# Conditioned local attention on one core: other order at both ends, and the second key half behind query bank 1 in the loop

## The chip, the cores and the metric

The kernel runs on one core of one Trainium2 chip. A core has five engines that run side by side and meet only at semaphores: TensorE (PE in the rows; PEld is its weight load), VectorE (DVE), ScalarE (ACT), GpSimd (POOL) and SyncE (SP, which issues DMAs). The metric is the device time of one execution in microseconds; lower is better.

## What is computed

Two sequences of 1024 tokens with 256 channels, 16 heads of 64. Each token attends to four keys only: one made from the conditioning vector, and those of its left neighbour, itself and its right neighbour. Values are the same projections as the keys, but for the conditioning one. Cut to what matters:

```python
q = (x @ WQ_w + WQ_b).reshape(Bx, Lx, nh, d)
k = (x @ WK_w + WK_b).reshape(Bx, Lx, nh, d)
ak = (ax @ WK_w + WK_b).reshape(Bx, 1, nh, d)
av = (ax @ WV_w + WV_b).reshape(Bx, 1, nh, d)
pad_k = jnp.pad(k, ((0, 0), (1, 1), (0, 0), (0, 0)))
k_shift = jnp.stack([pad_k[:, t:Lx + t] for t in range(3)], axis=3)
K = jnp.concatenate([akb, k_shift], axis=3)
V = jnp.concatenate([avb, k_shift], axis=3)
scores = jnp.einsum('blhd,blhjd->blhj', q, K) / jnp.sqrt(jnp.float32(d))
alphas = jax.nn.softmax(scores, axis=-1)
att = jnp.einsum('blhj,blhjd->blhd', alphas, V).reshape(Bx, Lx, nh * d)
return x + att @ WO_w + WO_b
```

## The kernel before, in words

The 2048 tokens are 16 tiles of 128 (NT = 16). Each engine has a program of its own, written out by hand, and walks a loop over steps; the order of instructions in a program is the order on that engine, and semaphores hold an instruction until what it needs is there. Every matmul operand is split into a rounded high part and a rest (hi, lo), so each product is three matmuls (function three, lines 667 to 669 of before).

Of tile t, PE makes keys (key, two halves of 512 columns into banks 3 and 4, twelve matmuls), queries (query, three banks 0 to 2 of 384, 384 and 256 or 288 columns; each bank is seeded with the bias by ACT first, seed_q, L351), later turns the attention sum (turn, eight transposes, L802), turns the stack of probabilities (turn_alpha, one transpose, L808), and projects (project, two halves of twelve matmuls into bank 7, seeded with x by ACT, seed_out, L383; the second half ends with a stack matmul for the conditioning value and the biases, L825).

ACT copies keys out of their bank (keep_key, L343), seeds, weighs 14 of 48 head slices of the shifted keys (weigh, L367, one small copy per head; POOL does the other 34), rounds the turned attention (high, at_hi, L406), copies the probability stack (high_stack L389, keep_alpha L395), makes the exponential (L399) and takes the projected tile to y (L493). In two of its steps it also rounds the next group of x (high_x, L333).

DVE multiplies queries with the three shifted keys (multiply, L546, one per query bank), reduces to scores (L589), makes the softmax (L600 to L617) and the low parts of the turned attention (low, at_lo, L552: one half before the score reduce, one after the maximum). It waits in low for ACT's high, and PE's turn_alpha waits for low's second half, since both use the same bank. POOL weighs and adds (L306, L310, L319). SP moves keys by one token between partitions with DMAs and stores the output.

In PE's loop body i (L843 on) the order is: query bank 2 of tile i, turn of tile i-2, second half projection of tile i-3, query bank 0 of tile i+1, keys of tile i+3, first half projection of tile i-2, turn_alpha of tile i-1, query bank 1 of tile i+1. In ACT's body i: seed of bank 2, keep_alpha, second half of keep_key of tile i+2, four weightings, high_stack, seed of bank 0 of tile i+1, high of tile i-2, four weightings, y, six weightings, seed_out, seed of bank 1, exponential, first half of keep_key of tile i+3. Bodies 1 and 2 differ: there PE also makes the conditioning values (key_and_condition) and the matrix M (make_m) that the stack matmul uses, which ACT copies to m_ext.

At the start 14 matmuls on zeros clear the query banks while weights load. At the end DVE alone weighs tile 15 with ACT's help (L650 to L657) and PE projects tiles 14 and 15.

Of the kernel before, what the change touches and what calls it, by code (L numbers as in the profile page):

```python
# [12 lines left out]
def program(nc, x, xt, cols, wq, wqt, bq, wk, bk, wv, wo, bo, out):  # L13
# [3 lines left out]
    P = 128  # L17
# [5 lines left out]
    CENTRE = 1  # L23
    RING = 4
    HALF = 512
    CLEARS = 14
    SCALE = float(D) ** -0.5
    SA = B * H
    GROUP = 4
# [29 lines left out]
    with ExitStack() as ctx:  # L59
# [101 lines left out]
        a_const = at_ps[1][:, AT + KC * SA:AT + (KC + 1) * SA]  # L161

        def out_bank(t):
            return q_ps[0] if t == NT - 1 else out_ps

        def scores_of(t):
            base = SCORE + (t // TB) * H
# [10 lines left out]
        @block.sync  # L178
        def _(sp):
            def load_xt(g):  # L180
                if g >= 2:
                    sp.wait_ge(s_xthi, g - 1)
                    if g == 2:
                        sp.wait_ge(s_xlo0, 1)
                        sp.wait_ge(s_xlo1, 1)
                    else:
                        sp.wait_ge(s_xtlo, g - 2)
                sp.dma_start(xt_raw[:, g % 2, :, :, :], xt_pieces[:, 2 * g:2 * g + 2, :, :]).then_inc(s_xt[g % 2], 16)

            def load_x(g):  # L190
                after(sp, s_seed, (g - 1) * GROUP)
                if g == 1:
                    sp.wait_ge(s_m, 1)
                sp.dma_start(x_raw[:, g % 2, :, :], x_groups[:, g * GROUP:(g + 1) * GROUP, :]).then_inc(s_x[g % 2], 16)

            sp.dma_start(xt_raw[:, 0, 0, :, :], xt_pieces[:, 0, :, :]).then_inc(s_xt0, 16)
            for c in range(KC):
                sp.dma_start(wk_raw[:, c, :], wk[c * P:(c + 1) * P, :]).then_inc(s_wk[c], 16)
            for c in range(KC):
                sp.dma_start(wq_raw[:, c, :], wq[c * P:(c + 1) * P, :]).then_inc(s_wq[c], 16)  # L200
            sp.dma_start(bias[:, 0:E], row(bq).broadcast_to([P, E])).then_inc(s_bq, 16)
            sp.dma_start(xt_raw[:, 0, 1, :, :], xt_pieces[:, 1, :, :]).then_inc(s_xt[0], 16)
            sp.dma_start(wq_t, wqt.rearrange("p (k c) -> p k c", k=EC)).then_inc(s_wqt, 16)
            load_xt(1)

            def load_wo(n):
                sp.dma_start(wo_raw[:, n * EC // 2:(n + 1) * EC // 2, :],
                             wo[:, n * EC // 2 * C:(n + 1) * EC // 2 * C].rearrange("p (k c) -> p k c", c=C)
                             ).then_inc(s_wo[n], 16)

            def ends(j):

                here, before = j % RING, (j - 1) % RING
                if j < NT:
                    sp.wait_ge(s_ksb, 2 * (j + 1))
                if j > 0:
                    edge = j % TB == 0
                    of = nbk_row[:, :] if edge else keys[0:1, here, CENTRE, :]
                    if edge:
                        sp.wait_ge(s_nbk, 1)  # L220
                    sp.dma_start(keys[P - 1:P, before, 2, :], of).then_inc(s_up[(j - 1) % 3], 16)
                if j < NT:
                    edge = j % TB == 0
                    of = nbk_row[:, :] if edge else keys[P - 1:P, before, CENTRE, :]
                    if j == 0:
                        sp.wait_ge(s_nbk, 1)
                    sp.dma_start(keys[0:1, here, 0, :], of).then_inc(s_down[j % 3], 16)

            def shift(j):
                here = j % RING  # L230
                for a, b in ((0, ROWS), (ROWS, P - 1)):
                    sp.dma_start(keys[a + 1:b + 1, here, 0, :], keys[a:b, here, CENTRE, :]).then_inc(s_shift[j % 3], 16)
                    if j >= 2:
                        sp.dma_start(keys[a:b, here, 2, :], keys[a + 1:b + 1, here, CENTRE, :]).then_inc(s_shift[j % 3], 16)

            ends(0)
            shift(0)
            ends(1)
            shift(1)
            sp.dma_start(wv_raw, wv.rearrange("(k p) e -> p k e", p=P)).then_inc(s_wv, 16)  # L240
            load_wo(0)
            for i in range(NT + 3):
                if i + 2 <= NT:
                    ends(i + 2)
                if i + 2 < NT:
                    shift(i + 2)
                if i == 0:
                    load_wo(1)
                    load_x(0)
                if i == 2:  # L250
                    load_x(1)
                if i % GROUP == 0 and 2 <= i // GROUP + 2 < NG:
                    load_xt(i // GROUP + 2)
                if 0 <= i - 3 < NT:
                    t = i - 3
                    sp.wait_ge(s_y, t + 1)
                    sp.dma_start(out_tiles[t * P:(t + 1) * P, :], y[:, t % 2, :]).then_inc(s_out[t % 2], 16)
                    if t % GROUP == GROUP - 1 and 2 <= (t + 1) // GROUP + 1 < NG:
                        load_x((t + 1) // GROUP + 1)
            for s in s_out:  # L260
                sp.wait_ge(s, 16 * NT // 2)
# [60 lines left out]

        @block.scalar
        def _(act):
            act.dma_start(col[:, :], cols).then_inc(s_col, 16)
            act.dma_start(nbk_row[:, :], row(bk)).then_inc(s_bkrow, 16)
            act.dma_start(bo_row[BO:BO + 1, :], row(bo)).then_inc(s_bo, 16)
# [46 lines left out]
            def seed_out(t):  # L374
                act.wait_ge(s_x[(t // GROUP) % 2], 16 * (t // GROUP // 2 + 1))
                if t == 0:
                    act.wait_ge(s_msb, 2 * B)
                    act.wait_ge(s_mlo, B)
                if t == NT - 1:
                    act.wait_ge(s_qk, NQ * NT)  # L380
                else:
                    after(act, s_y, t)
                act.activation(out_bank(t)[:, 0:C], x_raw[:, (t // GROUP) % 2, t % GROUP, :], ACT.Copy).then_inc(s_seed, 1)  # L383
# [8 lines left out]
            def keep_alpha(t):  # L392
                act.wait_ge(s_alt, t + 1)
                after(act, s_p2, t - 2)
                act.activation(alpha_t[:, t % 3, :], at_ps[1][0:MR, 0:P], ACT.Copy).then_inc(s_altsb, 1)  # L395
# [66 lines left out]
            for i in range(1, NT + 3):  # L462
                if i < NT:
                    if i == 1:
                        act.wait_ge(s_abias, 1)
                    seed_q(i, 2)
                if i == NT:
                    high_stack(NT - 1)
                if 0 <= i - 2 < NT - 1:
                    keep_alpha(i - 2)  # L470
                if i > 2 and i + 2 < NT:
                    keep_key(i + 2, 1)
                weigh(i - 1, 0, 4)
                if i < NT:
                    high_stack(i - 1)
                if i + 1 < NT:
                    seed_q(i + 1, 0)
# [5 lines left out]
                if i <= 2:  # L483
                    high_wo(i - 1)
                    keep_key(i + 2, 0)
                    keep_key(i + 2, 1)
                weigh(i - 1, 4, 8)
                if 0 <= i - 3 < NT:
                    t = i - 3
                    act.wait_ge(s_p2, t + 1)  # L490
                    if t >= 2:
                        act.wait_ge(s_out[t % 2], 16 * (t // 2))
                    act.activation(y[:, t % 2, :], out_bank(t)[:, 0:C], ACT.Copy).then_inc(s_y, 1)  # L493
                if i == NT:
                    seed_out(NT - 2)
                    seed_out(NT - 1)
                weigh(i - 1, 8, ACT_HEADS)
                if i % GROUP == 0 and 2 <= i // GROUP + 1 < NG:
                    high_x(i // GROUP + 1)
                if i == 2:  # L500
# [6 lines left out]
                                           ACT.Copy).then_inc(s_msb, 1)  # L507
                if 0 <= i - 2 < NT - 2:
                    seed_out(i - 2)
                if i + 1 < NT:  # L510
                    seed_q(i + 1, 1)
                if i < NT and i != 2:
# [5 lines left out]
        def _(dve):  # L518
# [126 lines left out]
            for n in range(2):  # L645
# [2 lines left out]
                           for v, slot in ((weighted, t % 2), (keys, t % RING)))  # L648
                a = alpha[:, t % 2, S0:S0 + 2 * H].rearrange("p (s h) -> p s h", h=H)[:, :, heads]
                dve.tensor_tensor(now, of, a.unsqueeze(3).broadcast_to([P, 2, H // 2, D]), ALU.mult).then_inc(s_lastw, 1)  # L650
            for n in range(2):
                now = weighted[:, t % 2, :, n * HALF:(n + 1) * HALF]
                dve.wait_ge(s_lastw, n + 1)
# [1 line left out]
                dve.wait_ge(s_last01, n + 1)  # L655
                dve.wait_ge(s_lastatt, (n + 1) * H // 2)
                dve.tensor_tensor(now[:, 0, :], now[:, 0, :], now[:, 2, :], ALU.add).then_inc(s_lastsum, 1)  # L657
                if n == 0:
                    low(NT - 2, 0)
                    low(NT - 2, 1)  # L660
            low(NT - 1, 0)
            low(NT - 1, 1)

# [1 line left out]
        def _(pe):  # L665
# [177 lines left out]
            for i in range(1, NT + 1):  # L843
# [13 lines left out]
                    project(i - 3, 1)  # L857
                if i + 1 < NT:
                    query(i + 1, 0)
                if i > 1 and i + 3 < NT:  # L860
                    key(i + 3)
                if 1 <= i - 2 < NT - 2:
                    project(i - 2, 0)
                if i < NT:
                    turn_alpha(i - 1)
                if i + 1 < NT:
                    query(i + 1, 1)


            turn(NT - 1, 0)  # L870
            turn_alpha(NT - 1)
            project(NT - 2, 0)
            turn(NT - 1, 1)
            project(NT - 2, 1)
            project(NT - 1, 0)
            project(NT - 1, 1)

# [37 lines left out]
```

## Time and profile before

| | us |
|---|---|
| median of three runs | 196.48 |
| the three runs | 196.2, 196.48, 355.71 |
| profiled execution, its own time | 197.57 |
| its span | 195.4 |
| mean granted TensorE clock, share of full | 0.982 |

The span runs from the first to the last instruction of the profiled execution; its own time holds what lies around the span as well. Times in rows are counted from the start of the span.

### The profile page before, as it was taken

To read this page: it belongs to the slowest core of one execution; us is meant where nothing else is said; L and a number is where in the kernel's file an instruction comes from. 1 tells how busy PE (TensorE), PEld (TensorE's weight loads), DVE (VectorE), ACT (ScalarE), POOL (GpSimd) and SP (SyncE) were. 2 spreads that over 40 slices of the span, in tenths; PEclk is the share of its full clock that TensorE was granted. 3 is DMA by queue.
4 is the path that set the end of the run, shared out by engine and by line. 5 is a ranking of instruction groups with operands and counts; after the bars stand their busy time and mean duration, and the time that the engine had idled before them with its cause. 6 is when DMAs were issued, how large, how long until landed. Compare 5 with 4: busy or idle time off the path is not lost.

```text
span 195.4 us, 3595 instructions
## 1 busy us (share of the span) xinstructions
PE 182.3 (93%) x1145; PEld 165.5 (85%) x1145; DVE 162.5 (83%) x209; ACT 140.1 (72%) x440; POOL 147.6 (76%) x79
## 2 busy tenths in 40 slices
PE   7999999889999999999999999999999979696694
PEld 5799588778799999999999999999998968585684
DVE  0743988679849699999898999999999899999940
ACT  3764337557797698959696989687878887684950
POOL 2912009799983989999999999998999999998100
PEclk9999999978999999999999999999999999997999
DMA  5998867870648065614771707074708080000001
GB/s 159 422 412 225 263 245 231 307 216 3 180 143 238 5 187 164 198 47 140 207 213 38 215 28 223 24 215 134 220 28 239 2 241 3 27 2 27 30 0 54
DMA packets 11270, 29.09 MB, mean 149 GB/s; under 512 B 2706, under 2 KB 4755, under 8 KB 11124
## 3 DMA queue, kind: packets, MB, share of 16 engines
q1 hardware_dynamic: 10788, 27.81, 46.3%
q10 hardware_dynamic: 464, 1.06, 1.9%
q8 instruction: 9, 0.15, 0.3%
q14 instruction: 9, 0.07, 0.1%
HBM read 9.99 MB, written 2.10 MB: 62 GB/s over the span
## 4 chain that ended last, share of the span: by engine, by line
PE 77%; DVE 13%; ACT 5%; issue 2%; POOL 0%; ACTq 0%; DVEq 0%; POOLq 0%
PE bank L667 20%; PE bank L669 19%; PE bank L668 19%; PE bank L802 6%; DVE bank L589 5%; DVE qk L546 4%; PE bank L831 3%; ACT weighted L367 3%; PE bank L734 3%; DVE at_lo L552 2%; PE bank L758 2%; PE bank L784 2%; PE bank L825 1%; DVE inv L611 1%; ACT bank L351 1%
## 5 line engine op out<-in xcount | busy, mean ns | idle before, releaser
L306 POOL TENSOR_TENSOR weighted<-keys,alpha 128x2176 f32<-128x2176 f32 x15 | 59.5, 3969 | 13.7 <-DVE alpha L617 13.7
L546 DVE TENSOR_TENSOR qk<-bank,keys 128x1152 f32<-128x1152 f32 (+1 forms) x45 | 52.9, 1219 | 7.0 <-PE bank L669 5.8
L367 ACT ACTIVATE weighted<-keys,alpha 128x64 f32<-128x64 f32 x226 | 58.6, 339 | 0.0
L589 DVE TENSOR_REDUCE bank<-qk 128x48 f32<-128x3072 f32 x16 | 53.6, 3352 | 0.1
L667 PE MATMUL bank<-wo_hi,at_hi 128*128 128x256 f32 x128 | 37.9, 296 | 4.7 <-ACT bank L383 4.7
L319 POOL TENSOR_TENSOR weighted<-weighted 128x1024 f32<-128x1024 f32 x15 | 36.0, 2399 | 7.9 <-ACT weighted L367 7.3
L668 PE MATMUL bank<-wo_hi,at_lo 128*128 128x256 f32 x128 | 36.2, 283 | 0.0
L669 PE MATMUL bank<-wo_lo,at_hi 128*128 128x256 f32 x128 | 36.1, 282 | 0.0
L310 POOL TENSOR_TENSOR weighted<-weighted 128x1024 f32<-128x1024 f32 x15 | 36.1, 2404 | 0.0
L667 PE MATMUL bank<-wq_hi,xt_hi 128*128 128x384 f32 (+3 forms) x98 | 33.3, 340 | 1.7 <-ACT bank L351 1.6
L669 PE MATMUL bank<-wq_lo,xt_hi 128*128 128x384 f32 (+3 forms) x98 | 31.8, 325 | 0.0
L668 PE MATMUL bank<-wq_hi,xt_lo 128*128 128x384 f32 (+3 forms) x98 | 31.7, 323 | 0.0
L351 ACT ACTIVATE bank<-bias 128x384 f32<-128x384 f32 (+2 forms) x48 | 21.9, 458 | 13.0 <-DVE alpha L617 9.7
L667 PEld LDWEIGHTS bank<-wo_hi,at_hi 128*128 128x128 f32 x128 | 24.4, 191 | 5.9 <-issue 5.4
L667 PE MATMUL bank<-wk_hi,xt_hi 128*128 128x512 f32 x60 | 24.9, 415 | 0.0
L668 PEld LDWEIGHTS bank<-wo_hi,at_lo 128*128 128x128 f32 x128 | 24.5, 192 | 0.4
L669 PEld LDWEIGHTS bank<-wo_lo,at_hi 128*128 128x128 f32 x128 | 24.5, 191 | 0.0
L343 ACT ACTIVATE keys<-bank 128x512 f32<-128x512 f32 x32 | 18.9, 593 | 7.0 <-PE bank L669 7.0
L668 PE MATMUL bank<-wk_hi,xt_lo 128*128 128x512 f32 x60 | 23.8, 396 | 0.0
L669 PE MATMUL bank<-wk_lo,xt_hi 128*128 128x512 f32 x60 | 23.7, 395 | 0.0
L552 DVE TENSOR_TENSOR at_lo<-bank,at_hi 128x512 fp32r<-128x512 f32 x32 | 21.7, 681 | 0.8 <-ACT at_hi L406 0.8
L667 PEld LDWEIGHTS bank<-wq_hi,xt_hi 128*128 128x128 f32 x98 | 18.7, 191 | 3.4 <-ACT bank L351 2.7
(89 smaller groups left out, 280.4 us busy)
## 6 DMA issues: line engine op xcount, KB each, us to landing
keys<-keys SPq DMA_DIRECT2D x30, 448.0 KB, 4.3
x_raw<-in_x SPq DMA_DIRECT2D x4, 512.0 KB, 4.8
out<-y SPq DMA_DIRECT2D x16, 128.0 KB, 2.4
keys<-keys SPq DMA_DIRECT2D x30, 60.0 KB, 4.2
xt_raw<-in_xt SPq DMA_DIRECT2D x3, 512.0 KB, 5.7
keys<-in_wqt SPq DMA_DIRECT2D x1, 1028.0 KB, 9.6
weighted<-in_wk SPq DMA_DIRECT2D x2, 512.0 KB, 5.0
weighted<-in_wq SPq DMA_DIRECT2D x2, 512.0 KB, 6.6
```

What stands on the lines that cost most here:

```text
L306: pool.tensor_tensor(now.rearrange("p (h d) -> p h d", d=D), of.rearrange("p (h d) -> p h d", d=D), a, ALU.mult).then_inc(s_wm, 1)
L310: pool.tensor_tensor(weighted[:, t % 2, 0, :], weighted[:, t % 2, 0, :], weighted[:, t % 2, 1, :], ALU.add).then_inc(s_w01, 1)
L319: pool.tensor_tensor(weighted[:, t % 2, 0, :], weighted[:, t % 2, 0, :], weighted[:, t % 2, 2, :], ALU.add).then_inc(s_att, 1)
L343: act.activation(keys[:, j % RING, CENTRE, n * HALF:(n + 1) * HALF], k_ps[n][:, :], ACT.Copy).then_inc(s_ksb, 1)
L351: act.activation(q_ps[n][:, 0:c1 - c0], bias[:, c0:c1], ACT.Copy).then_inc(s_qbias, 1)
L367: ins = act.activation(weighted[:, t % 2, 2, c0:c0 + D], keys[:, t % RING, 2, c0:c0 + D], ACT.Copy, scale=alpha[:, t % 2, S0 + k:S0 + k + 1])
L546: dve.tensor_tensor(qk[:, :, c0:c1], q, keys[:, t % RING, :, c0:c1], ALU.mult).then_inc(s_qk, 1)
L552: dve.tensor_tensor(at_lo[:, t % 2, half, :], at_ps[n][:, :].rearrange("p (k t) -> p k t", t=P), at_hi[:, t % 2, half, :].bitcast(F32), AL ...
L589: dve.tensor_reduce(s[:, 1:, :], qk[:, :, :].rearrange("p s (h d) -> p s h d", d=D), AX_X, ALU.add).then_inc(s_score, 1)
L667: pe.matmul(out_ap, hi, w_hi, start=first, stop=False, skip_group_check=True)
L668: pe.matmul(out_ap, lo, w_hi, start=False, stop=False, skip_group_check=True)
L669: return pe.matmul(out_ap, hi, w_lo, start=False, stop=last, skip_group_check=True)
```

## The change

The edits at the ends: one clearing matmul fewer; the first half of wk is loaded from ACT's queue instead of SP's; in step 1 ACT weighs tile 0 between the two key copies of tile 3; tile 14 is projected into query bank 1 instead of the output bank, both last seeds are made at the end of body 15, and the last projections, roundings and weightings are reordered. The edit in the loop: from body 3 on, PE makes the second half of the keys of tile i+3 behind query bank 1 of tile i+1, at the end of the body; in body 2 both halves of tile 5 go there.

```diff
-    CLEARS = 14
+    CLEARS = 13
...
         def out_bank(t):
-            return q_ps[0] if t == NT - 1 else out_ps
+            return {NT - 1: q_ps[0], NT - 2: q_ps[1]}.get(t, out_ps)
...
-            for c in range(KC):
-                sp.dma_start(wk_raw[:, c, :], wk[c * P:(c + 1) * P, :]).then_inc(s_wk[c], 16)
+            sp.dma_start(wk_raw[:, 1, :], wk[P:2 * P, :]).then_inc(s_wk[1], 16)
...
         def _(act):
+            act.dma_start(wk_raw[:, 0, :], wk[0:P, :]).then_inc(s_wk[0], 16)
             act.dma_start(col[:, :], cols).then_inc(s_col, 16)
...
-                if t == NT - 1:
+                if t >= NT - 2:
                     act.wait_ge(s_qk, NQ * NT)
...
+                if 0 <= i - 2 < NT - 1:
+                    keep_alpha(i - 2)
                 if i == NT:
                     high_stack(NT - 1)
-                if 0 <= i - 2 < NT - 1:
-                    keep_alpha(i - 2)
                 if i > 2 and i + 2 < NT:
                     keep_key(i + 2, 1)
-                weigh(i - 1, 0, 4)
                 if i < NT:
+                    weigh(i - 1, 0, 4)
                     high_stack(i - 1)
...
                 if i <= 2:
                     high_wo(i - 1)
                     keep_key(i + 2, 0)
+                    if i == 1:
+                        weigh(0, 4, ACT_HEADS)
                     keep_key(i + 2, 1)
-                weigh(i - 1, 4, 8)
+                if i == NT:
+                    weigh(i - 1, 0, 4)
+                elif i != 1:
+                    weigh(i - 1, 4, 8)
...
-                if i == NT:
-                    seed_out(NT - 2)
-                    seed_out(NT - 1)
-                weigh(i - 1, 8, ACT_HEADS)
+                if i != 1:
+                    weigh(i - 1, 8, ACT_HEADS)
...
+                if i == NT - 1:
+                    seed_out(NT - 2)
+                    seed_out(NT - 1)
                 if i + 1 < NT:
                     seed_q(i + 1, 1)
...
                 dve.tensor_tensor(now, of, a.unsqueeze(3).broadcast_to([P, 2, H // 2, D]), ALU.mult).then_inc(s_lastw, 1)
+                if n == 0:
+                    low(NT - 2, 0)
+                    low(NT - 2, 1)
...
                 dve.tensor_tensor(now[:, 0, :], now[:, 0, :], now[:, 2, :], ALU.add).then_inc(s_lastsum, 1)
-                if n == 0:
-                    low(NT - 2, 0)
-                    low(NT - 2, 1)
...
                     query(i + 1, 0)
-                if i > 1 and i + 3 < NT:
-                    key(i + 3)
+                if i > 2 and i + 3 < NT:
+                    key(i + 3, 0)
                 if 1 <= i - 2 < NT - 2:
                     project(i - 2, 0)
                 if i < NT:
                     turn_alpha(i - 1)
                 if i + 1 < NT:
                     query(i + 1, 1)
+                if i == 2:
+                    key(5)
+                elif i > 2 and i + 3 < NT:
+                    key(i + 3, 1)
...
+            project(NT - 2, 0)
+            project(NT - 2, 1)
             turn(NT - 1, 0)
             turn_alpha(NT - 1)
-            project(NT - 2, 0)
             turn(NT - 1, 1)
-            project(NT - 2, 1)
             project(NT - 1, 0)
             project(NT - 1, 1)
```

The order on PE in the loop, at the end of body 3 and the start of body 4, before. bank6 takes the turned stack, bank1 and bank2 are query banks of tile 4, bank5 takes the first half of the turn.

```order
L808 MATMUL bank6<-ident,stack 96x128 [waits s_lo1,s_stlo]
L667 MATMUL bank1<-wq_hi,xt_hi 128x384 [waits s_qbias]
L668 MATMUL bank1<-wq_hi,xt_lo 128x384
L669 MATMUL bank1<-wq_lo,xt_hi 128x384
L667 MATMUL bank1<-wq_hi,xt_hi 128x384
L668 MATMUL bank1<-wq_hi,xt_lo 128x384
L669 MATMUL bank1<-wq_lo,xt_hi 128x384
L667 MATMUL bank2<-wq_hi,xt_hi 128x288 [waits s_qbias]
```

Bank 2 follows bank 1 directly. The same place now; bank4 is the second key half, and the line numbers of the functions are six higher.

```order
L814 MATMUL bank6<-ident,stack 96x128 [waits s_lo1,s_stlo]
L673 MATMUL bank1<-wq_hi,xt_hi 128x384 [waits s_qbias]
L674 MATMUL bank1<-wq_hi,xt_lo 128x384
L675 MATMUL bank1<-wq_lo,xt_hi 128x384
L673 MATMUL bank1<-wq_hi,xt_hi 128x384
L674 MATMUL bank1<-wq_hi,xt_lo 128x384
L675 MATMUL bank1<-wq_lo,xt_hi 128x384
L673 MATMUL bank4<-wk_hi,xt_hi 128x512 [waits s_ksb,s_xtlo]
```

The six matmuls of the second key half now stand between bank 1 and bank 2; before they stood ahead of the projection in front of L808.

The order on ACT in body 1, before: from the rounding of wo to the exponential (L399).

```order
L447 ACTIVATE wo_hi<-wo_raw 128x1024
L343 ACTIVATE keys<-bank 128x512 x2
L367 ACTIVATE weighted<-keys,alpha 128x64 x10
L351 ACTIVATE bank<-bias 128x384
L399 ACTIVATE bank<-bank 128x64
```

Both key copies stood ahead of the ten weightings. The same place now:

```order
L447 ACTIVATE wo_hi<-wo_raw 128x1024
L343 ACTIVATE keys<-bank 128x512
L367 ACTIVATE weighted<-keys,alpha 128x64 x10
L343 ACTIVATE keys<-bank 128x512
L351 ACTIVATE bank<-bias 128x384
L399 ACTIVATE bank<-bank 128x64
```

The weightings moved between the two key copies; the exponential is still behind all of them.

The order on DVE at the end, behind the last probabilities, before:

```order
L650 TENSOR_TENSOR weighted<-keys,alpha 128x2x512 x2
L654 TENSOR_TENSOR weighted<-weighted 128x512
L657 TENSOR_TENSOR weighted<-weighted 128x512
L552 TENSOR_TENSOR at_lo<-bank,at_hi 128x512 x2
L654 TENSOR_TENSOR weighted<-weighted 128x512
L657 TENSOR_TENSOR weighted<-weighted 128x512
L552 TENSOR_TENSOR at_lo<-bank,at_hi 128x512 x2
```

The low parts of tile 14 are the first pair of L552. The same place now:

```order
L656 TENSOR_TENSOR weighted<-keys,alpha 128x2x512
L558 TENSOR_TENSOR at_lo<-bank,at_hi 128x512 x2
L656 TENSOR_TENSOR weighted<-keys,alpha 128x2x512
L663 TENSOR_TENSOR weighted<-weighted 128x512
L666 TENSOR_TENSOR weighted<-weighted 128x512
L663 TENSOR_TENSOR weighted<-weighted 128x512
L666 TENSOR_TENSOR weighted<-weighted 128x512
L558 TENSOR_TENSOR at_lo<-bank,at_hi 128x512 x2
```

That pair moved up behind the first weighting.

## Rows read from the trace of the kernel before

**Rows 1.** The page: busy time (share of the span), and granted clock by slices.
```profile
PE 182.3 (93%) x1145; PEld 165.5 (85%) x1145; DVE 162.5 (83%) x209; ACT 140.1 (72%) x440; POOL 147.6 (76%) x79
...
PEclk9999999978999999999999999999999999997999
```
**Rows 2.** Windows: length, busy us of each engine (instructions), granted clock, DMA.
```profile
57.65:154.00 96.35, 96.35 (x645) 91.00 (x644) 91.73 (x112) 78.60 (x258) 87.33 (x40) 1.00 0.49 140
```
**Rows 3.** Timeline of PE: start, us, engine, line, operation, out<-in [idle <-releaser].
```profile
91.17 0.40 PE L667 MATMUL bank<-wk_hi,xt_hi 128*128 128x512 f32 x1
...
93.96 0.28 PE L667 MATMUL bank<-wo_hi,at_hi 128*128 128x256 f32 x1
...
95.38 0.27 PE L808 MATMUL bank<-ident,stack 128*96 128x128 f32 x1
...
96.55 0.29 PE L667 MATMUL bank<-wq_hi,xt_hi 128*128 128x288 f32 x1
...
170.87 0.28 PE L808 MATMUL bank<-ident,stack 128*96 128x128 f32 x1 [0.65 <-DVE at_lo L552]
```
**Rows 4.** Timeline of DVE: at_lo subtracts of steps 4, 13, 14 and the end.
```profile
74.43 0.68 DVE L552 TENSOR_TENSOR at_lo<-bank,at_hi 128x512 fp32r<-128x512 f32 x1
...
160.95 0.68 DVE L552 TENSOR_TENSOR at_lo<-bank,at_hi 128x512 fp32r<-128x512 f32 x1
...
165.66 0.68 DVE L552 TENSOR_TENSOR at_lo<-bank,at_hi 128x512 fp32r<-128x512 f32 x1
...
170.05 0.68 DVE L552 TENSOR_TENSOR at_lo<-bank,at_hi 128x512 fp32r<-128x512 f32 x1
...
189.03 0.69 DVE L552 TENSOR_TENSOR at_lo<-bank,at_hi 128x512 fp32r<-128x512 f32 x1 [0.78 <-ACT at_hi L406]
```
**Rows 5.** Timeline of ACT: one loop step from 134.48, two more rows.
```profile
72.82 1.05 ACT L333 ACTIVATE xt_hi<-xt_raw 128x1024 fp32r<-128x1024 f32 x1
...
134.48 0.59 ACT L343 ACTIVATE keys<-bank 128x512 f32<-128x512 f32 x1
...
136.45 1.07 ACT L406 ACTIVATE at_hi<-bank 128x512 fp32r<-128x512 f32 x2
...
140.19 0.36 ACT L383 ACTIVATE bank<-x_raw 128x256 f32<-128x256 f32 x1
...
188.39 0.60 ACT L406 ACTIVATE at_hi<-bank 128x512 fp32r<-128x512 f32 x1 [0.90 <-PE bank L802]
```
**Rows 6.** Timeline of PE, ACT and DVE in step 1.
```profile
35.94 0.39 PE L669 MATMUL bank<-wk_lo,xt_hi 128*128 128x512 f32 x1
...
36.42 0.60 ACT L343 ACTIVATE keys<-bank 128x512 f32<-128x512 f32 x1 [2.58 <-PE bank L669]
...
39.92 0.23 DVE L609 TENSOR_REDUCE total<-bank 128x16 f32<-128x64 f32 x1 [2.54 <-ACT bank L399]
```
**Rows 7.** Timeline of ACT and PE: seed of the output bank, first projection matmul.
```profile
168.07 0.37 ACT L383 ACTIVATE bank<-x_raw 128x256 f32<-128x256 f32 x1
...
168.59 0.36 PE L667 MATMUL bank<-wo_hi,at_hi 128*128 128x256 f32 x1 [1.21 <-ACT bank L383]
```
**Rows 8.** Timeline of PE at the start.
```profile
1.31 6.31 PE L831 MATMUL bank<-at_hi 128*128 128x512 f32 x14 [1.31 <-POOL at_hi L265]
```
**Rows 9.** Timeline of PE and ACT: bodies 1 and 2, and the longest hole.
```profile
39.83 0.44 PE L667 MATMUL bank<-wq_hi,xt_hi 128*128 128x384 f32 x1 [1.45 <-ACT bank L351]
...
51.59 0.44 PE L667 MATMUL bank<-wq_hi,xt_hi 128*128 128x384 f32 x1
...
54.08 0.48 ACT L351 ACTIVATE bank<-bias 128x384 f32<-128x384 f32 x1
...
177.71 0.35 PE L667 MATMUL bank<-wo_hi,at_hi 128*128 128x256 f32 x1 [2.26 <-ACT bank L383]
```
**Rows 10.** Timeline of PE at the end: the last turn and the last matmul.
```profile
187.70 0.66 PE L802 MATMUL bank<-ident,weighted 128*128 128x128 f32 x4 [0.34 <-DVE weighted L657]
...
192.53 0.28 PE L825 MATMUL bank<-m_ext,alpha_t 96*128 96x256 f32 x1
```

## The prediction

> **What bounds the kernel now.** I read the page first, then the windows, then the timeline of one engine at a time. On the page TensorE (PE) is busy 93% of a span of 195.4 us [rows 1]. The windows say where: from 57.65 to 154 us PE is busy 96.35 of 96.35 us at full granted clock, VectorE (DVE) 91.73, ScalarE (ACT) 78.60 [rows 2]. So the loop is PE's as long as there are keys to make.
>
> I call a step by the tile i whose scores DVE makes, and measure steps by DVE's second at_lo subtract. It starts at 74.43 in step 4 and at 160.95 in step 13: 86.52 us, nine times 9.61, PE's own step. From step 13 to step 14, at 170.05, it takes only 9.10: without keys, DVE sets the pace [rows 4]. A PE that never stands in the loop gains nothing from another order. What the order can do is make it stand.
>
> **The change, the loop.** Before, both halves of a tile's keys stand ahead of L808, PE's transpose of the probability stack; now the second half stands between query bank 1 and query bank 2, behind L808. No work is added on PE. But ACT's order in the loop is as it was: its copy of the second key half (L343) comes early in its step, and behind it stand four weighting copies, the stack copy, a query seed and then the two at_hi copies (L406), for which DVE's first at_lo subtract waits. Before, that key half is long done when ACT comes to it; now ACT has to wait for it, and the wait closes a ring. I add it up from one L808 to the next:
> - L808 to the end of the six bank 1 matmuls, where bank 2 started and the key half now starts: 95.38 to 96.55, 1.17 [rows 3].
> - First to last of the six key matmuls: twelve were issued from 91.17 to 93.96, a pitch of 0.233, so five pitches, 1.16 [rows 3]. Start of the last one to ACT's copy of the bank: 35.94 to 36.42, 0.48, with some slack 0.50 [rows 6].
> - ACT from the key copy to the first at_hi copy: 134.48 to 136.45, 1.97 [rows 5].
> - The at_hi copy to the at_lo subtract that waits for it: 188.39 to 189.03, 0.64 [rows 4, 5].
> - First to second at_lo subtract, the score reduce between them: 165.66 to 170.05, 4.39 [rows 4].
> - Second at_lo subtract to the L808 that waits for it: 170.05 to 170.87, 0.82 [rows 3, 4].
>
> The sum is 10.65 us against PE's 9.61: each step loses 1.04. In that step DVE stands about 1.0 us for at_hi, and PE about 1.0 us in front of the projection and L808.
>
> A second ring runs through the seed of the output bank, which the projection ahead of L808 needs: 2.83 to ACT's key copy (the first two items), 5.71 from there to the seed (134.48 to 140.19) [rows 5], 0.52 from the seed to the projection (168.07 to 168.59) [rows 7], and 1.42 for its twelve matmuls (93.96 to 95.38) [rows 3]. That is 10.48, just below the first ring. In the two steps in which ACT also rounds a group of x (L333, 1.05 busy, of which 0.95 shifts what follows [rows 5]) the ring is 11.43: 0.78 more, twice.
>
> Steps 4 to 13 then take 9 x 10.65 + 2 x 0.78 = 97.4 instead of 86.5: **+10.9**. From below this term is 0 (PE's 9.61 stays the bound); from above, with 0.1 per step more for reactions, +12. After step 13 the steps are DVE's again, so nothing is given back there.
>
> Does ACT really hold what is behind a waiting copy? In step 1 DVE's sum waited 2.54 us for the exponential (L399), which stood on ACT behind the late key copy at 36.42 and ten weightings [rows 6]. The Trainium skill ("TensorE: Matmul & The Clock Gate", Architectural detail: the array is 16× 32×32, not 1× 128×128) says that only PE's queue may pull weight loads ahead, and that ACT and DVE serve theirs strictly in order. By that rule the ring holds at 10.65; if ACT could pass a waiting copy the step would stay at 9.61. The row agrees with the rule.
>
> **The change, the start.** One of 14 clearing matmuls goes: 6.31 us for 14, 0.45 each [rows 8]. The first half of wk leaves from ACT's queue, which saves its place behind xt on SP; the three small loads now stand behind it there. Later waits for the weights can take some of the gain back: between -0.45 and +0.2, and I take -0.3.
>
> In step 1 ACT's ten weightings move from behind the copy of tile 3's second key half into the 2.58 us in which ACT waits for it [rows 6]. DVE's sum at 39.92 loses its wait of 2.54 but for the exponential itself, some 0.3 by my estimate; with the start it stands 2.5 earlier. POOL's last add of tile 0 and PE's turn move with it. PE's hole of 1.45 us before 39.83, and the low clock (7 and 8 tenths in the slices from 39 to 49 us) that came behind it, should go too [rows 1, 9]. Query bank 0 of tile 3, which starts at 51.59 behind make_m, I then find at 47.9 [rows 9].
>
> In step 2 part of that is given back. The keys of tile 5 filled PE between that bank and L808 while ACT copied m_ext and seeded; now they stand behind bank 1, whose seed at 54.08 comes only 3.45 earlier, as ACT's m_ext copies follow make_m [rows 9]. PE stands from 49.05 to about 51.15, 2.1 us. Then 1.14 for bank 1, 2.79 for the keys and 0.80 for bank 2 lead to 55.9; the turn, two half projections, a query bank, a key half and another half projection put step 3's L808 at about 63.7, and 9.83 later (10.65 less 0.82) step 4's second subtract at 73.5: 0.9 earlier than 74.43. But the clock may fall after that hole. Behind holes of 1.45 and 2.26 us it did (7 tenths in the slice from 176 to 181 us is the second); behind one of 1.21 it did not [rows 1, 7, 9]. The lost share of those slices is 1.0 to 2.5 us. 2.1 lies nearest to 2.26, so I take the fall at 1.7: step 4 stands at **+0.8**, bounds -2 and +2.
>
> **The change, the end.** High and low parts of tile 14 no longer stand behind ACT's first eight weightings and DVE's first four operations; the projection of tile 14 goes to query bank 1 and fills PE ahead of the last turn. Before, PE issued three half projections and two stack matmuls between that turn at 187.70 and the last stack matmul at 192.53 [rows 10]; one half projection and one stack matmul (1.42 and 0.12) now stand ahead of it. The last turn comes no earlier: DVE's last add still waits for ACT's sixteenth weighting, and the turn a little for the copy of the stack. I get **-1.3**, bounds -1.7 and 0. ACT's two extra seeds (0.37 each) sit where ACT waits for the last subtract anyway and cost nothing; without that cover 0.7.
>
> **Sum.** +0.8 + 10.9 - 1.3 = +10.4. The profiled execution took 197.57 us (195.4 and 2.2 around it), so 208.0 by it; the median of the runs, 196.48, is 1.1 lower, and I forecast 206.9.
>
> **Rivals.** (a) Not slower: PE's 9.61 stays the loop's bound. It does if the ring is at most 9.61, that is if the stretch from the key copy to the at_lo subtract (1.97 and 0.64) were 1.04 shorter. Then the loop term is 0 and the sum -0.5, or -2.2 without the clock fall: 194.3 to 196.0. For it: ACT is busy only 78.60 of 96.35. Against it: in ACT's order nothing behind the key copy may go ahead of it. (b) Half: reactions are shorter than in my rows, step 10.1, loop +5.5: 201.5. (c) PE's new holes of 1.0 us let the clock fall. At half clock bank 1 and the key half take 2.5 us longer on the ring; in every step that is 232, in one of three 215. Against it: a hole of 1.21 was followed by no fall [rows 1, 7]. [...]
>
> **How the numbers follow.** My forecast 0.78 (its own range 203.5 to 211), (a) 0.10, (b) 0.06, (c) 0.06. The range for 8 in 10 is 200.5 to 211.5. Within 2% of 196.48 is 192.6 to 200.4, about what a measurement of this kernel can tell from no change: (a) lies there but for a small part. Faster 0.03, same 0.10, slower 0.87.
>
> **What would show it.** In the loop: L808 every 10.6 us instead of 9.61; ACT's key copy with an idle time of over 1 us put down to PE; the first at_lo subtract waiting for at_hi; PE idle in front of L808 or of the projection. In step 1 no 2.54 us wait of the sum; in step 2 a hole of 2 us ahead of query bank 1. At the end, one half projection less behind the last turn. I am wrong if PE still fills the loop, or if the granted clock is low in it.

## The result and the profile after

The changed kernel takes 209.26 us (median of 4 runs, 207.73 to 209.31) against 196.44 for the kernel before in the same session: a ratio of 1.061, 95% interval 1.058 to 1.065. That is slower, as predicted, 2.4 above the predicted 206.9 and inside the range. The profiled execution took 209.31 us with a span of 207.2; before, 197.57 and 195.4. Ratios here leave disturbed runs out, medians do not, so the two need not agree to the last tenth; the profiled executions of e2_loop_only and e5_both_rings, told below, were disturbed ones, and only steps of theirs at full granted clock are read.

The page after, which answers to [rows 1]: busy time, then TensorE's granted clock in 40 slices of 5.2 us.

```profile
PE 185.2 (89%) x1144; PEld 163.5 (79%) x1144; DVE 164.5 (79%) x209; ACT 139.6 (67%) x440; POOL 146.8 (71%) x79
...
PEclk9999999999699999999999999999999996999999
```

PE's share fell from 93% to 89%: it stands now. Windows after: the one of [rows 2], then steps 4 to 13 (length, busy us of PE, PEld, DVE, ACT, POOL, granted clock, DMA).

```profile
57.65:154.00 96.35, 89.36 (x583) 81.07 (x582) 82.51 (x100) 71.39 (x236) 77.68 (x36) 1.00 0.45 128
76.00:173.47 97.47, 89.33 (x575) 80.75 (x576) 84.55 (x102) 70.86 (x236) 81.12 (x37) 1.00 0.44 126
```

In the window in which PE was busy 96.35 of 96.35 us it is now busy 89.36, at full granted clock. The 7 us lost there are waits, not slower work. Every engine does less in it, so none has become the bound.

One step of the loop, timelines of ACT, DVE and PE (start, us, engine, line, operation, operands, and in brackets the idle time ahead and what ended it). L558 is the at_lo subtract, L814 the stack's transpose (L808 before), L673 a projection's first matmul.

```profile
91.08 0.60 ACT L343 ACTIVATE keys<-bank 128x512 f32<-128x512 f32 x1 [1.62 <-PE bank L675]
...
93.06 1.07 ACT L406 ACTIVATE at_hi<-bank 128x512 fp32r<-128x512 f32 x2
...
101.75 0.60 ACT L343 ACTIVATE keys<-bank 128x512 f32<-128x512 f32 x1 [1.62 <-PE bank L675]
```
```profile
93.67 0.69 DVE L558 TENSOR_TENSOR at_lo<-bank,at_hi 128x512 fp32r<-128x512 f32 x1 [0.93 <-ACT at_hi L406]
94.28 3.35 DVE L595 TENSOR_REDUCE bank<-qk 128x48 f32<-128x3072 f32 x1
...
98.07 0.68 DVE L558 TENSOR_TENSOR at_lo<-bank,at_hi 128x512 fp32r<-128x512 f32 x1
```
```profile
97.19 0.36 PE L673 MATMUL bank<-wo_hi,at_hi 128*128 128x256 f32 x1 [0.60 <-ACT bank L383]
...
98.89 0.28 PE L814 MATMUL bank<-ident,stack 128*96 128x128 f32 x1
```

The ring can be read off row by row: the key copy at 91.08 waits 1.62 for PE, at_hi follows at 93.06 (1.98 later), the first subtract at 93.67 has waited 0.93 for it, the second comes at 98.07, L814 at 98.89, and the next key copy at 101.75: 10.67 after the one before. The step of the loop was 9.61.

The start and PE's three longest holes, timelines of ACT, DVE and PE:

```profile
5.38 0.63 ACT L412 ACTIVATE xt_hi<-xt_raw 128x512 fp32r<-128x512 f32 x1 [1.38 <-DMA xt_raw<-in_xt]
```
```profile
28.07 0.22 DVE L606 TENSOR_REDUCE top<-bank 128x16 f32<-128x64 f32 x1
...
37.95 0.23 DVE L615 TENSOR_REDUCE total<-bank 128x16 f32<-128x64 f32 x1 [0.47 <-ACT bank L399]
```
```profile
52.15 0.44 PE L673 MATMUL bank<-wq_hi,xt_hi 128*128 128x384 f32 x1 [2.04 <-ACT bank L351]
...
172.60 0.35 PE L673 MATMUL bank<-wo_hi,at_hi 128*128 128x256 f32 x1 [1.99 <-ACT bank L383]
...
191.18 0.36 PE L673 MATMUL bank<-wo_hi,at_hi 128*128 128x256 f32 x1 [2.26 <-ACT bank L383]
```

The 2.54 us wait of step 1's sum [rows 6] is down to 0.47. The hole ahead of query bank 1 in step 2 is there (2.04), with a 6 of the granted clock in its slice. A second one of 1.99, at 172.60, also has a 6 in its slice; the third, 2.26 at 191.18, has none.

The table divides every profiled execution by DVE's second at_lo subtract: where step 4's stands, steps 4 to 13 (nine steps), 13 to 14, 14 to 15, and from step 15's to the end of the span. The experiments are told below.

| kernel | step 4 | 4 to 13 | 13 to 14 | 14 to 15 | to the end | ratio of times |
|---|---|---|---|---|---|---|
| before | 74.43 | 86.52 | 9.10 | 9.10 | 16.25 | 1 |
| after | 76.00 | 97.47 | 10.06 | 9.10 | 14.57 | 1.061 |
| e1_loop_back | 71.81 | 86.53 | 9.09 | 9.09 | 14.58 | 0.978 |
| e3_copy_late | 73.48 | 92.88 | 9.09 | 9.09 | 15.26 | 1.023 |
| e4_ring_longer | 79.93 | 104.61 | 9.09 | 9.10 | 14.57 | 1.102 |
| e2_loop_only | | 97.51 | 9.10 | | | 1.070 |
| e5_both_rings | | 91.04 | | | | 1.015 |
| e6_keys5_back | 72.23 | 97.48 | 10.04 | 9.10 | 14.55 | 1.044 |
| e8_seed_early | 74.13 | 96.05 | 9.10 | 10.00 | 15.22 | 1.047 |
| e7_ends_wk_sp | 71.11 | 86.53 | 9.10 | 9.10 | 15.06 | 0.982 |
| e9_key_behind_turn | 72.08 | 88.95 | 9.43 | 9.10 | 15.34 | 1.006 |
| e10_all_cut | 70.46 | 88.97 | 9.42 | 9.10 | 16.75 | 0.998 |

After against before: +1.57, +10.95, +0.96, 0, -1.68, in sum +11.8, which is the difference of the spans.

### The profile page after: what moved, and what is told of

It reads as the page before. It is cut to its first block, busy times and chain, and to the rows that moved or that the text cites. A ratio compares the mean times of both kernels' runs of the same rounds, so it can differ in the third digit from the quotient of the medians.

```text
span 207.2 us, 3603 instructions
## 1 busy us (share of the span) xinstructions
PE 185.2 (89%) x1144; PEld 163.5 (79%) x1144; DVE 164.5 (79%) x209; ACT 139.6 (67%) x440; POOL 146.8 (71%) x79
## 4 chain that ended last, share of the span: by engine, by line
PE 46%; ACT 28%; DVE 10%; issue 7%; POOL 4%; DMA 4%; ACTq 1%; DVEq 0%
ACT weighted L367 16%; PE bank L673 14%; PE bank L675 12%; PE bank L674 12%; ACT at_hi L406 5%; DVE bank L595 3%; PE bank L740 3%; DVE qk L552 3%; DMA xt_raw<-in_xt 2%; POOL weighted L305 2%; PE bank L764 2%; DMA keys<-keys 2%; DVE wk_lo L531 2%; ACT y L498 1%; PE bank L808 1%
## 5 line engine op out<-in xcount | busy, mean ns | idle before, releaser
L552 DVE TENSOR_TENSOR qk<-bank,keys 128x1152 f32<-128x1152 f32 (+1 forms) x45 | 53.5, 1221 | 11.2 <-PE bank L675 9.7
L673 PE MATMUL bank<-wo_hi,at_hi 128*128 128x256 f32 x128 | 38.6, 302 | 12.7 <-ACT bank L383 12.7
L673 PEld LDWEIGHTS bank<-wo_hi,at_hi 128*128 128x128 f32 x128 | 24.5, 191 | 17.6 <-issue 17.4
L673 PE MATMUL bank<-wq_hi,xt_hi 128*128 128x384 f32 (+3 forms) x98 | 33.4, 341 | 2.2 <-ACT bank L351 2.2
L558 DVE TENSOR_TENSOR at_lo<-bank,at_hi 128x512 fp32r<-128x512 f32 x32 | 21.8, 685 | 11.0 <-ACT at_hi L406 11.0
L673 PE MATMUL bank<-wk_hi,xt_hi 128*128 128x512 f32 x60 | 25.2, 420 | 0.0
L674 PE MATMUL bank<-wk_hi,xt_lo 128*128 128x512 f32 x60 | 24.3, 405 | 0.0
L675 PE MATMUL bank<-wk_lo,xt_hi 128*128 128x512 f32 x60 | 24.3, 405 | 0.0
L673 PEld LDWEIGHTS bank<-wq_hi,xt_hi 128*128 128x128 f32 x98 | 18.9, 193 | 4.0 <-ACT bank L351 2.8
```

What stands on the lines that cost most here:

```text
L552: dve.tensor_tensor(qk[:, :, c0:c1], q, keys[:, t % RING, :, c0:c1], ALU.mult).then_inc(s_qk, 1)
L558: dve.tensor_tensor(at_lo[:, t % 2, half, :], at_ps[n][:, :].rearrange("p (k t) -> p k t", t=P), at_hi[:, t % 2, half, :].bitcast(F32), AL ...
L673: pe.matmul(out_ap, hi, w_hi, start=first, stop=False, skip_group_check=True)
L674: pe.matmul(out_ap, lo, w_hi, start=False, stop=False, skip_group_check=True)
L675: return pe.matmul(out_ap, hi, w_lo, start=False, stop=last, skip_group_check=True)
```

## The experiments

**Which part costs?** First the edits at the ends without the one in the loop.

```diff
-                if i > 2 and i + 3 < NT:
-                    key(i + 3, 0)
+                if i > 1 and i + 3 < NT:
+                    key(i + 3)
...
-                if i == 2:
-                    key(5)
-                elif i > 2 and i + 3 < NT:
-                    key(i + 3, 1)
```

> The changed kernel with PE's order in the loop (and in body 2) put back as it was before; the edits at both ends stay. My theory (the loss is the ring that closes over the late second key half): the loop goes back to 9.61 per step, the 2.04 us hole of step 2 and both falls of the clock go; what is left are the ends, about -3 in steps 0 to 2 and -1.7 at the end, so 191 to 194 us, ratio 0.975 to 0.99. Rival (the loss comes from the edits at the ends, the later loads or ACT's new order): 207 to 210, ratio about 1.06.

Measured 193.19 us, ratio 0.978 (0.973 to 0.983): the theory. The granted clock is 9 in all 40 slices. Run again later it gave 0.983 (0.974 to 0.992).

Then the counterpart, the kernel before with only the loop's edit:

```diff
-                if i > 1 and i + 3 < NT:
-                    key(i + 3)
+                if i > 2 and i + 3 < NT:
+                    key(i + 3, 0)
...
+                if i == 2:
+                    key(5)
+                elif i > 2 and i + 3 < NT:
+                    key(i + 3, 1)
```

> The kernel before with only the edit in the loop (second key half behind query bank 1, and in body 2 both halves of tile 5). My theory: the loop's +10.9, about +1 between steps 13 and 14, and in body 2 a hole ahead of query bank 1 that costs 2 to 3: 210 to 212, ratio 1.07 to 1.08, steps of 10.67 in the trace. Rival (the ends make the loss): 196 to 198, ratio 1.00 to 1.01.

Measured 211.78, ratio 1.070 (1.063 to 1.077). Steps 4 to 13 take 97.51 (81.60 to 179.11 in its profile). The about +1 that I expected between steps 13 and 14 did not come: that step is 9.10, at a granted clock of 1.00. The loop's edit makes all the loss, the ends gain. They gain less beside it (1.070 to 1.061) than alone (1 to 0.978); what makes the difference was not followed.

**Is it the ring through ACT's order?** One experiment lengthens it and adds no work, one cuts it. In bodies 3 to 13 four weightings move between the key copy and at_hi:

```diff
+                if 2 < i <= NT - 3:
+                    weigh(i - 1, 4, 8)
                 if 0 <= i - 2 < NT:
                     high(i - 2, 0)
...
-                elif i != 1:
+                elif i == 2 or i > NT - 3:
                     weigh(i - 1, 4, 8)
```

> The changed kernel with four more of ACT's weightings (0.24 each) put between the key copy and the at_hi copies in bodies 3 to 13, where they stood behind them; no work is added on any engine. My theory: the ring is 0.96 longer, so a step takes 11.6 instead of 10.67, and ten or eleven steps cost +9 to +10: 217 to 220, ratio 1.10 to 1.12. Rival (the step is bound by PE's work or by its clock, ACT's order does not matter): no change, 208 to 210.

Measured 217.73, ratio 1.102 (1.092 to 1.112). DVE's timeline, two steps (line numbers are two higher here):

```profile
110.42 0.69 DVE L560 TENSOR_TENSOR at_lo<-bank,at_hi 128x512 fp32r<-128x512 f32 x1 [1.88 <-ACT at_hi L406]
114.81 0.68 DVE L560 TENSOR_TENSOR at_lo<-bank,at_hi 128x512 fp32r<-128x512 f32 x1
122.02 0.69 DVE L560 TENSOR_TENSOR at_lo<-bank,at_hi 128x512 fp32r<-128x512 f32 x1 [1.88 <-ACT at_hi L406]
126.42 0.68 DVE L560 TENSOR_TENSOR at_lo<-bank,at_hi 128x512 fp32r<-128x512 f32 x1
```

The wait for at_hi is 1.88 where it was 0.93, 0.95 for 0.96 put in, and the step 11.62. The steps with a rounding of x no longer stand out (114.81 to 126.42 is one, 11.61), where they took 11.39 in the changed kernel. That fits a second ring that is now the shorter one; it is tested by itself below. Now the cut:

```diff
-                if i > 2 and i + 2 < NT:
-                    keep_key(i + 2, 1)
...
                     high(i - 2, 1)
+                if i > 2 and i + 2 < NT:
+                    keep_key(i + 2, 1)
```

> The changed kernel, PE's order untouched, with ACT's copy of the second key half moved behind both at_hi copies of its step (from body 3 on). My theory (a ring through ACT's order): at_hi no longer stands behind the late key half, the ring is cut, steps go back to 9.6 to 9.8, the fall of the clock behind step 13 is gone, the hole of step 2 stays: 195 to 198, ratio 0.995 to 1.01. Rival (PE's order costs by itself, on PE or through its clock): steps stay at 10.6 and the time at 208 to 210.

Measured 202.61, ratio 1.023 (1.010 to 1.036): between the two. The first subtract no longer waits for at_hi, yet a step takes 10.11. The expectation missed: a second ring stood right behind the first, as the prediction had said and the expectation left out. Timeline of PE and ACT in this kernel:

```profile
88.99 1.03 PE L808 MATMUL bank<-ident,weighted 128*128 128x128 f32 x8
...
94.25 0.36 PE L673 MATMUL bank<-wo_hi,at_hi 128*128 128x256 f32 x1 [0.26 <-ACT bank L383]
...
95.73 0.27 PE L814 MATMUL bank<-ident,stack 128*96 128x128 f32 x1
...
99.10 1.04 PE L808 MATMUL bank<-ident,weighted 128*128 128x128 f32 x8
```
```profile
89.62 1.09 ACT L406 ACTIVATE at_hi<-bank 128x512 fp32r<-128x512 f32 x2 [1.57 <-PE bank L808]
...
93.72 0.39 ACT L383 ACTIVATE bank<-x_raw 128x256 f32<-128x256 f32 x1
...
99.73 1.09 ACT L406 ACTIVATE at_hi<-bank 128x512 fp32r<-128x512 f32 x2 [1.58 <-PE bank L808]
```

From the turn (L808) at 88.99 to at_hi at 89.62, to the seed at 93.72, to the projection at 94.25, to L814 at 95.73, then bank 1, the key half and bank 2 to the next turn at 99.10, and at_hi at 99.73: 10.11 after 89.62. So the seed was tested, in the changed kernel alone and together with the late copy:

```diff
                     act.activation(y[:, t % 2, :], out_bank(t)[:, 0:C], ACT.Copy).then_inc(s_y, 1)
+                if 1 <= i - 2 < NT - 2:
+                    seed_out(i - 2)
...
-                if 0 <= i - 2 < NT - 2:
-                    seed_out(i - 2)
+                if i == 2:
+                    seed_out(0)
```

> The changed kernel with only the seed of the output bank moved ahead on ACT, right behind the copy of y; the copy of the second key half stays where it was. My theory of two rings: the first (key copy, at_hi, subtracts, L808) is untouched, so normal steps stay at 10.67; the second gets 1.43 shorter, so the two steps with a rounding of x fall from 11.39 to 10.67, and PE's hole of 1.99 between steps 13 and 14 shrinks by about 1.4, with no fall of the clock behind it: 206 to 208. Rival (the seed is what closes the ring in every step): steps of 9.6 to 10 and 198 to 202. Rival (nothing moves): 208.5 to 210.

Measured 207.49, ratio 1.047 (1.040 to 1.053). Steps 4 to 13 take 96.05, nine times 10.67, with no longer step among them; step 13 to 14 is 9.10 again. A fall of the clock came one step later instead (14 to 15, 10.00).

> The previous experiment (the late copy of the second key half behind both at_hi copies, steps of 10.11) with ACT's seed of the output bank also moved ahead, from behind the last six weightings of a body to right behind the copy of y, 1.43 us earlier. PE's order stays that of the changed kernel. My theory: what was left is a second ring, turn 0.63 at_hi 4.10 seed 0.53 projection 1.48 L808 2.57 bank 2 0.80 turn, 10.11 in all; with the seed 1.43 earlier it is 8.7, below PE's 9.61, so steps go to 9.61, steps 4 to 13 take 86.5, and the time is 194.5 to 197. Rival (PE's order with the key half behind L808 costs by itself): steps stay at 10.1 and the time at 201 to 203.

Measured 201.18, ratio 1.015 (1.009 to 1.020). Better, and again short of the expectation: a normal step is 9.86. One such step, timelines of DVE, PE and ACT (line numbers are two higher here, L810 is the turn):

```profile
95.81 0.68 DVE L560 TENSOR_TENSOR at_lo<-bank,at_hi 128x512 fp32r<-128x512 f32 x1
...
101.28 0.69 DVE L560 TENSOR_TENSOR at_lo<-bank,at_hi 128x512 fp32r<-128x512 f32 x1
...
105.67 0.68 DVE L560 TENSOR_TENSOR at_lo<-bank,at_hi 128x512 fp32r<-128x512 f32 x1
```
```profile
96.64 0.28 PE L816 MATMUL bank<-ident,stack 128*96 128x128 f32 x1
...
100.01 1.03 PE L810 MATMUL bank<-ident,weighted 128*128 128x128 f32 x8
```
```profile
100.65 1.09 ACT L406 ACTIVATE at_hi<-bank 128x512 fp32r<-128x512 f32 x2 [1.32 <-PE bank L810]
```

That is a third ring: second subtract 0.83 L816 3.37 turn 0.64 at_hi 0.63 first subtract 4.39 second subtract, 9.86 in all. The 3.37 are bank 1, the key half and bank 2. All three rings pass through bank 1 and the key half, and the six matmuls of the late key half put 1.40 us into each. So it was moved on PE behind the turns of the next body (the edit comes on top of the late key copy and the early seed on ACT):

```diff
                     turn(i - 2, 1)
+                if i > 3 and i + 2 < NT:
+                    key(i + 2, 1)
...
-                elif i > 2 and i + 3 < NT:
-                    key(i + 3, 1)
```

> The experiment with both of ACT's copies moved, and on PE the second key half of the loop one place later still: not behind query bank 1 of a body but behind query bank 2 and the two turns of the next one. My theory now: three rings run through the stretch from L808 to the turn, and with the key half in it they are 10.67, 10.11 and, the third, L808 3.37 turn 0.63 at_hi 0.63 first subtract 4.40 second subtract 0.83 L808, 9.86; outside that stretch the key half lengthens none, the third is 8.46, and PE's 9.61 is the bound again: steps 4 to 13 take 86.5 to 88, the hole of step 2 stays, 194.5 to 197.5. Rival (a key half behind L808 costs in whatever place, on PE or through a fourth ring): steps of 9.8 or more, 199 to 201.

Measured 199.78, ratio 1.006 (1.000 to 1.013); the profiled execution, 197.03, is the fastest of ten. The time is above the 194.5 to 197.5 I expected and in the rival's range, but not by the rival's steps of 9.8 or more: normal steps are 9.61 or less (92.91, 102.16, 111.76 in its trace), so the three rings no longer set the step. Steps 4 to 13 take 88.95, where I expected up to 88. What is longer are the two steps with a rounding of x, 11.7 (10.2 before). DVE and ACT in one of them:

```profile
72.08 0.68 DVE L560 TENSOR_TENSOR at_lo<-bank,at_hi 128x512 fp32r<-128x512 f32 x1
73.95 0.22 DVE L617 TENSOR_REDUCE total<-bank 128x16 f32<-128x64 f32 x1 [1.19 <-ACT bank L399]
```
```profile
72.39 1.05 ACT L333 ACTIVATE xt_hi<-xt_raw 128x1024 fp32r<-128x1024 f32 x1
73.34 0.47 ACT L351 ACTIVATE bank<-bias 128x384 f32<-128x384 f32 x1
73.75 0.16 ACT L399 ACTIVATE bank<-bank 128x64 f32<-128x64 f32 x1
```

DVE's sum waits 1.19 for the exponential, which stands on ACT behind the rounding of x. With the edits at the ends alone DVE waits for no exponential from step 4 to 13; here such waits make 2.8 us, about what the loop lost. Why ACT comes late there was not tested.

**The hole of step 2, and all together.** In the changed kernel only tile 5's keys were put back in body 2:

```diff
+                if i == 2:
+                    key(5)
-                if i > 2 and i + 3 < NT:
+                elif i > 2 and i + 3 < NT:
                     key(i + 3, 0)
```

> The changed kernel with one thing put back: in body 2 both key halves of tile 5 stand ahead of L808 again. My theory: the hole of 2.04 us ahead of query bank 1 and the fall of the clock behind it go; step 3's second at_lo subtract comes 3 to 4 us earlier than 64.93, the loop keeps its 10.67 a step: 205 to 207. Rival (the ring would have absorbed that lead: the loop starts no earlier): 208 to 210.

Measured 205.55, ratio 1.044 (1.039 to 1.049). Step 3's subtract stands at 60.61 instead of 64.93, step 4's 3.77 earlier; the loop takes its 97.48 as before. The same edit on top of the experiment with the key half behind the turns:

> The same with the two key halves of tile 5 in body 2 ahead of L808 again, so that the hole of step 2 goes too. My theory: nothing of the late key half's price is left, and the time is that of the edits at the ends alone: 191.5 to 194. Rival (the late half leaves a price of its own): 195 to 198.

Measured 197.56, ratio 0.998 (0.994 to 1.002), the profiled execution 196.82. The expectation missed by over 3, and the rival's 195 to 198 came: the late half, or the moves on ACT that go with it, still has a price. Against the ends alone, run beside it,

> The first experiment once more (edits at the ends alone, PE's order in the loop as before), for a comparison on one chip with the one above. Expected 192.9 to 193.8; if the late key half with its rings cut gains something over it, the one above is lower by over 0.5, if it costs something, higher.

at 194.58, ratio 0.983, with a profiled execution of 192.92, it gains 1.1 up to step 4 (70.46 to 71.53), loses 2.4 in the loop, 0.3 between steps 13 and 14 and 2.2 behind step 15, where its clock also fell. The two kernels with the early seed that ran this stretch at full clock lose 0.65 to 0.8 there (15.22 and 15.34 to 14.57). What becomes of the rest was not pursued: the ends alone remain the best version.

**The load of wk.** From the ends alone, its first half back on SP's queue:

```diff
-            act.dma_start(wk_raw[:, 0, :], wk[0:P, :]).then_inc(s_wk[0], 16)
...
-            sp.dma_start(wk_raw[:, 1, :], wk[P:2 * P, :]).then_inc(s_wk[1], 16)
+            for c in range(KC):
+                sp.dma_start(wk_raw[:, c, :], wk[c * P:(c + 1) * P, :]).then_inc(s_wk[c], 16)
```

> The first experiment (edits at the ends alone) with the first half of wk loaded from SP's queue again. My theory: loading it from ACT's queue delayed xt by 0.86 us and the first score by 0.4, where I had predicted a gain of 0.3; with it back, DVE's first top comes at about 27.3 instead of 28.1 and the time is 0.4 to 0.8 below the 193.2 of the first experiment: 192.4 to 192.8. Rival (the loads are not what is late at the start): no difference, 193.0 to 193.7, or longer.

```profile
3.97 0.63 ACT L412 ACTIVATE xt_hi<-xt_raw 128x512 fp32r<-128x512 f32 x1 [0.46 <-DMA xt_raw<-in_xt]
```

Measured 193.50, ratio 0.982 (0.978 to 0.986), the same as without it: the expected 0.4 to 0.8 did not show in the time. In the trace the first rounding of x stands at 3.97 (5.52 and 5.38 in the two traces of the ends alone), the first top at 27.65 (28.37 and 28.08) and step 4 at 71.11 (71.81 and 71.53); behind step 15 the clock fell in this execution and took 0.5 of it back.

## Why the prediction was right, and where it missed

- The loop, +10.9: right in cause and size, +10.95 measured. The ring was added up from the trace of before to 10.65, and is 10.67; a step with a rounding of x was put at 11.43 and is 11.39. The edit alone on the old kernel costs it (97.51), taking it out gives it back (86.53), and 0.96 put into the ring comes out as 0.95 per normal step.
- That ACT holds what stands behind a waiting copy: right, 1.62 in a normal step. The Trainium skill ("TensorE: Matmul & The Clock Gate", Architectural detail: the array is 16× 32×32, not 1× 128×128) says that ACT serves its queue strictly in order. The trace agrees: at_hi at 93.06 came behind the copy that had waited 1.62 and all that stands between the two.
- "A second ring ... 10.48, just below the first": right that there is one, and cutting the first made it the bound, at 10.11, shorter than 10.48 because the key copy that starts it no longer waits. The third, through DVE's reduce at 9.86, the prediction did not have. It changed nothing in the forecast, as only the longest counts, but it made the expectation with both copies moved too hopeful.
- The start, "I take -0.3": wrong in sign, +0.39 (top of step 0 at 28.07; the same row before stood at 27.68). The step that failed is the gain from wk's first half on ACT's queue, "which saves its place behind xt on SP". With it there xt lands later: xt_hi at 5.38, against 4.52 in the kernel before and 3.97 in the last experiment, with both halves behind xt on SP. The miss is outside the bounds I had given (-0.45 to +0.2).
- Steps 1 and 2: the sum's wait went (2.54 to 0.47), the hole was put at 2.1 and is 2.04, and the clock fell. The places are late: the sum is 1.97 earlier than before (37.95 to 39.92) and not 2.5, and bank 1 behind the hole starts at 52.15 and not at 51.15; 0.69 of that is the start. So step 4 stands at +1.57 where I had +0.8. Tile 5's late keys alone cost 3.77 by the experiment on body 2, the fall of the clock behind the hole included.
- "After step 13 the steps are DVE's again, so nothing is given back there": wrong by +0.96, and the term left out is a fall of the clock. PE's hole for the seed ahead of step 13's subtract grew from 1.22 (at 159.85 in the kernel before) to 1.99, the clock fell behind it, and step 13 to 14 took 10.06 at a mean granted clock of 0.86. In the experiment on the longer ring the same hole, 1.98, was followed by no fall, and that step is 9.09. Windows of that step, after and longer ring, and PE's hole in the longer ring:

```profile
173.47:183.53 10.06, 8.84 (x58) 8.55 (x58) 9.06 (x13) 6.81 (x24) 9.00 (x5) 0.86 0.08 26
```
```profile
184.54:193.63 9.09, 7.05 (x52) 6.71 (x52) 8.95 (x12) 6.68 (x24) 7.85 (x5) 1.00 0.04 14
```
```profile
182.71 0.36 PE L675 MATMUL bank<-wo_hi,at_hi 128*128 128x256 f32 x1 [1.98 <-ACT bank L383]
```

  So the hole alone costs this step nothing, and the low clock all of the 0.96. Three of the four executions of the changed kernel, at a mean clock of 0.983, took 209.2 to 209.3; the fourth, at 0.992, took 207.73.
- The end, -1.3: right in sign, -1.68, at the bound of -1.7. From the last turn to the last stack matmul it is 3.55 where it was 4.83 [rows 10], -1.28, as added up. "The last turn comes no earlier" missed: it stands 8.12 behind step 15's second subtract where it stood 8.55, 0.43 earlier. PE's timeline after:

```profile
200.75 0.63 PE L808 MATMUL bank<-ident,weighted 128*128 128x128 f32 x4 [0.83 <-ACT alpha_t L395]
...
204.30 0.28 PE L831 MATMUL bank<-m_ext,alpha_t 96*128 96x256 f32 x1
```

- Rivals: (a) and (b) are out by the step of 10.67. (c), the clock falling in every step, is out by the window's 1.00, and the longer ring, with longer waits, kept 1.00 from step 4 to 13 as well.

The time came out 2.4 above the forecast: 0.8 at step 4, 1.0 behind step 13, less 0.4 at the end, and 1.1 because the profiled execution of before stood that much above its median while that of after stands at its own.

## What to carry to other kernels

Moving work later on an engine that is full adds no work there, but ask which in-order queue waits for its result and what stands behind that wait: add up each closed chain from one such wait to the next and compare it with the engine's own step. Here there was not one ring but three, 10.67, 10.11 and 9.86, one behind the other, so that a cut paid only down to the next. Moving the waiting copies and then the key half itself brought the kernel back to the time before (0.998), not below it; the edits at the ends alone, with the loop left as it was, gave 0.978.

## What the runs showed of the hardware that was not expected

- The first load of one queue came later when a second queue loaded beside it: in all ten profiled kernels with 512 KB of wk on ACT's queue the first rounding of xt stood at 5.38 to 5.52, in the three with wk behind xt on SP's queue at 3.97 to 4.52.
- One and the same hole of PE was followed by a low clock in some executions and not in others. The 1.99 us ahead of step 13's subtract: a fall in the changed kernel and with tile 5's keys put back, none in the longer ring (1.98). The 2.26 us ahead of step 15's: a fall in the kernel before [rows 1, 9] and in the last experiment, none in the changed kernel (191.18) and with the ends alone.
- Many holes did not lower the clock: in the longer ring PE stood for 15.1 of 104.61 us from step 4 to 13, in holes of about 1.0 and up to 2.0, at a granted clock of 1.00. What decides about a fall is not settled by these runs.
